# Moving the input statistics behind the row shifts, and forming the three variances on GpSimd

## The chip, the cores and the metric

One core of a Trainium2 chip runs the whole program. The metric is the device time of one execution in microseconds (us); several executions are timed and their median is given. One further execution is taken by the hardware profiler, and all rows below come from it.

## What is computed

The block takes 16 batches `b` of 128 tokens by 128 features. Cut to what matters here:

```
q  = layernorm(x)                              # mean, variance over 128 features; 1/sqrt(v + eps)
x1 = x + tanh(g0) * attention(q, memory)       # 16 heads of size 8, keys masked
z  = layernorm(x1)
x2 = x1 + tanh(g1) * moe(z)                    # 16 experts, best 4; moe begins with an RMS norm of z
```

The layer norm of x needs a mean and one scale per token: `1/sqrt((v + eps) * 8)`, the 8 being the head size. The layer norm of x1 needs a mean and two scales: `1/sqrt(v + eps)`, and the layer norm joined with the RMS norm behind it, `1/sqrt((1 + eps) * v + eps * eps)`. Each of the three is formed as a variance term and then a power of -0.5. These three variance terms are "the three variances of each batch".

## The kernel before, in words

There are two stages. In the first one (about 11 to 133 us of the span) the program runs through steps 0 to 18, one step per batch, software pipelined and written out (`run_batches`): step b forms the softmax weights of batch b, the largest logits (row maxima) of batch b+1, the transposed queries and keys of batch b+2, the input norm of batch b+3, the weighted values and x1 of batch b-1, the token norm of batch b-2, and the routing of batch b-3. In the second stage the 64 pairs of a group of four batches and an expert go through matmuls, gates and a second product.

Nothing reorders the work at run time. Each engine has one in-order list of instructions written by hand, and semaphores join the lists. What matters of one step b:

- VectorE (`step` at L851): row maxima 0 (`maxima`, L690), `keys_lo` (L683), maxima 1, `token_norm(b-2)` (L675, which waits for GpSimd's `rs2_ready`), maxima 2, `statistics(b+3)` (L650, bn_stats of the input), maxima 3, `shift_rows` (L697 and L699, which turn the maxima into two extra rows of the query), `moments(b+3)` (L656, bn_aggr), `query_variance(b+3)` (L660), `evacuate_q2` (L738, which waits until TensorE has transposed the shifted query), `denominators`, `attention`, `add_attention` (L705, L709, L717: x1 of batch b-1), `token_statistics` (L722), `normalise(b+3)` (L667, which waits for `rs1_ready`), `token_moments` (L728, bn_aggr), `token_variances` (L733). Then maxima 0 of the next step.
- GpSimd (`step` at L408): `norms(b-2)` (L359, power of -0.5 of a 128x2 tile), `query_lo(b+2)` (L372), `keys_constant(b+2)` (L378), `rescaling(b-2)` (L366 and L367), `tokens_lo(b-3)` (L384), `query_scale(b+3)` (L354, power of a 128x1 tile). The `query_scale` calls of batches 0 to 2 run ahead of the loop.
- TensorE (`step` at L1069): shifted logits 0 and 1 (L996) mixed with logits 0 and 1 (L975), the token transpose (L1031), weighted values for units 0 and 1 (L1011, which wait for `x1_ready`), four matmuls of `keep_clock` (L1051), logits 2, shifted logits 2, weighted values 2 and 3, logits 3, shifted logits 3, three more `keep_clock`, the transposes of keys and queries (L964), of the attention (L1020) and of the shifted query (L985, which waits for `q2_ready` of L699), and the routing product (L1035). Logits 2 and 3 wait until maxima 0 and 1 have been read, because they use the same two PSUM banks.
- ScalarE: exponentials (L479), PSUM copies (among them L474, the transposed keys and queries), the query in half precision (L462) and the residual (L510).

The statistics, `query_variance` and `normalise` of a batch exist in steps 0 to 12 (b+3 < 16); `token_norm` and GpSimd's `norms` exist in steps 2 to 17, `token_moments` and `token_variances` in steps 1 to 16; the row maxima end with step 14. `largest_gates(0)`, `gate_logits(0)` and `softmax_gates(0)` of the routing stand on VectorE in steps 16, 15 and 17.

Of the kernel before, what the change touches and what calls it, by code (L numbers as in the profile page):

```python
# [15 lines left out]
ALU = mybir.AluOpType  # L16
# [6 lines left out]
B, S, D = 16, 128, 128  # L23
H, DH = 16, 8
# [4 lines left out]
LIMIT, ALPHA, EPS = 7.0, 1.702, 1e-5  # L29
# [21 lines left out]
def flamingo_block(nc, x, ctx_mem, seq_len, g_xattn, g_ffn, key_bias, norm_scale, wg, bg, w1, b1, w2, b2, out):  # L51
# [4 lines left out]
    with ExitStack() as stack:  # L56
        def sb(name, shape, dt=F32):
            return stack.enter_context(nc.sbuf_tensor(name, shape, dt))
# [4 lines left out]
        def sems(names):  # L63
            return [sem(n) for n in names.split()]

        def ring(name, shape, dt=F32, slots=2):
            return [sb(f"{name}{p}", shape, dt) for p in range(slots)]
# [18 lines left out]
        idf = sb("idf", [S, S])  # L86
        idh = sb("idh", [S, S], F16)
        neg_half = sb("neg_half", [S, 2])
        var_scale = sb("var_scale", [S, 2])
        var_shift = sb("var_shift", [S, 2])  # L90
        iota_i = sb("iota_i", [S, 1], I32)
        iota_f = sb("iota_f", [S, 1])
        sel = sb("sel", [D, E, I], F16)
# [26 lines left out]
        mv1 = ring("mv1_", [S, 2])  # L120
        rs1 = ring("rs1_", [S, 2])
# [11 lines left out]
        mv2 = ring("mv2_", [S, 2])  # L133
        v2 = ring("v2_", [S, 2])
# [52 lines left out]
        st1_ready, mv1_ready, var1_ready, rs1_ready, qf_ready, qhi_ready, q_ready, khi_ready, k_ready, v_ready = sems(  # L187
            "st1_ready mv1_ready var1_ready rs1_ready qf_ready qhi_ready q_ready khi_ready k_ready v_ready")
# [3 lines left out]
        pvs_ready, attT_done, pv_done, rden_ready, att_ready, x1_ready, st2_ready, mv2_ready, var2_ready, rs2_ready = sems(  # L192
            "pvs_ready attT_done pv_done rden_ready att_ready x1_ready st2_ready mv2_ready var2_ready rs2_ready")
# [38 lines left out]
        def at(t, w=D):  # L232

            return bass.ds(t * w, w)

        def value(eng, count):

            return count if isinstance(count, int) else eng.to_reg(count)
# [7 lines left out]
        def at_step(b, n):  # L246

            return isinstance(b, int) and b == n
# [94 lines left out]
        def _(pool):  # L343
# [6 lines left out]

            def query_scale(b, par):

                pool.wait_ge(var1_ready, b + 1)
                nc.gpsimd.tensor_tensor(rs1[par][:, 1:2], rs1[par][:, 0:1], neg_half[:, 0:1], ALU.pow).then_inc(rs1_ready, 1)  # L354

            def norms(b, par):

                pool.wait_ge(var2_ready, b + 1)
                nc.gpsimd.tensor_tensor(rs2[par][:, :], v2[par][:, :], neg_half[:, :], ALU.pow).then_inc(rs2_ready, 1)  # L359

# [34 lines left out]
            for b in range(2):  # L395
                query_scale(b, b)
# [241 lines left out]
        def _(dve):  # L638
# [9 lines left out]
            def statistics(b, half, par):  # L648
                dve.wait_ge(x_in[par], 16 * (half + 1))
                nc.vector.bn_stats(st1[par][:, :], xall[:, at(b)]).then_inc(st1_ready, 1)  # L650

            def moments(b, par):
                count = value(dve, b + 1)
                dve.wait_ge(dve_const, 1)
                dve.wait_ge(st1_ready, count)
                nc.vector.bn_aggr(mv1[par][:, :], st1[par][:, :]).then_inc(mv1_ready, 1)  # L656

            def query_variance(b, par):
                dve.wait_ge(mv1_ready, b + 1)
                nc.vector.tensor_scalar(rs1[par][:, 0:1], mv1[par][:, 1:2], EPS, float(DH), ALU.add, ALU.mult).then_inc(var1_ready, 1)  # L660
# [17 lines left out]
            def keys_lo(b, par):  # L678

                dve.wait_ge(khi_ready, b + 1)  # L680
                if early(b, 2):
                    nc.vector.tensor_copy(kst[par][:, :, 3 * DH:4 * DH], kx[:, bass.ds(b, 1), :].to_broadcast([S, H, DH]))
                nc.vector.scalar_tensor_tensor(kst[par][:, :, 2 * DH:3 * DH], heads(call[:, bass.ds(b * 2 * D, D)]),  # L683
                                               some_valid[:, bass.ds(b, 1)], kst[par][:, :, 0:DH], ALU.mult,
                                               ALU.subtract).then_inc(k_ready, 1)

            def maxima(b, par, i):

                dve.wait_ge(max_done, NB * b + i + 1)
                nc.vector.tensor_reduce(p_mx[:, max_row(i):H:NB], p_max[i % 2][:, :].rearrange("p (j s) -> p j s", s=S),  # L690
                                        AX_X, ALU.max).then_inc(max_read, 1)
# [10 lines left out]
            def denominators(b, par):  # L702

                dve.wait_ge(attT_done, b + 1)
                nc.vector.reciprocal(rden[par][:, :], p_att[:, :, DH]).then_inc(rden_ready, 1)  # L705
# [21 lines left out]
                dve.wait_ge(st2_ready, count)  # L727
                nc.vector.bn_aggr(mv2[par][:, :], st2[par][:, :]).then_inc(mv2_ready, 1)  # L728

            def token_variances(b, par):  # L730

                dve.wait_ge(mv2_ready, b + 1)
                nc.vector.scalar_tensor_tensor(v2[par][:, :], var_scale[:, :], mv2[par][:, 1:2], var_shift[:, :], ALU.mult,  # L733
                                               ALU.add).then_inc(var2_ready, 1)

            def evacuate_q2(b, par):
                dve.wait_ge(q2T_done, b + 1)
                nc.vector.tensor_copy(q2T[par][:, :, :].rearrange("p j s -> p (j s)"), p_q2T[:, 0:N]).then_inc(q2T_ready, 1)  # L738
# [17 lines left out]
            def largest_gates(part):  # L756
                r, batches = PARTS[part], range(B)[PARTS[part]]
                shape = [S, len(batches), E]
                dve.wait_ge(lg_ready, part + 1)
                for b in batches:  # L760
                    last = nc.vector.max(top8[:, b, :], lg[:, b, 0:E])
                link(last)
                nc.vector.tensor_tensor(below[:, r, :], lg[:, r, 0:E], top8[:, r, 0:1].to_broadcast(shape),
                                        ALU.subtract).then_inc(below_ready, 1)
                link(nc.vector.tensor_copy(top4[:, r, 0:TOP], top8[:, r, 0:TOP]))
                for b in batches:
                    last = nc.vector.match_replace(marked[:, b, :], top4[:, b, :], lg[:, b, :], BIG)
                link(last)
# [18 lines left out]
                    dve.wait_ge(gate_rows_ready, 1)  # L787
                nc.vector.tensor_copy(gT[0:2 * E, n * S:(n + count) * S], p[0:2 * E, 0:count * S]).then_inc(gT_ready, 1)

            for k in range(2):  # L790
                nc.vector.memset(var_scale[:, k:k + 1], (1.0, 1.0 + EPS)[k])
                nc.vector.memset(var_shift[:, k:k + 1], (EPS, EPS * EPS)[k])
            nc.vector.memset(neg_half[:, :], -0.5).then_inc(dve_const, 1)

            link(nc.vector.memset(kx[:, :, :], 0.0))
# [55 lines left out]
            def step(b, half, par, exists):  # L851

                if at_step(b, B):
                    largest_gates(0)
                if exists(1):
                    maxima(b + 1, 1 - par, 0)
                if exists(2):
                    keys_lo(b + 2, par)
                if exists(1):
                    maxima(b + 1, 1 - par, 1)  # L860
                if exists(-2):
                    token_norm(b - 2, par)
                if at_step(b, B - 1):
                    gate_logits(0)
                if at_step(b, B + 1):
                    softmax_gates(0)
                if exists(1):
                    maxima(b + 1, 1 - par, 2)
                if exists(3):
                    statistics(b + 3, half + 1 + par, 1 - par)  # L870
                if exists(1):
                    maxima(b + 1, 1 - par, 3)
                    shift_rows(b + 1, 1 - par)
                if exists(3):
                    moments(b + 3, 1 - par)
                if exists(3):
                    query_variance(b + 3, 1 - par)
                if exists(1):
                    evacuate_q2(b + 1, 1 - par)
                if exists(-1):  # L880
                    denominators(b - 1, 1 - par)
                if exists(-1):
                    attention(b - 1, 1 - par)
                    add_attention(b - 1, 1 - par)
                if exists(-1):
                    token_statistics(b - 1, 1 - par)
                if exists(3):
                    normalise(b + 3, 1 - par)
                if exists(-1):
                    token_moments(b - 1, 1 - par)  # L890
                    token_variances(b - 1, 1 - par)
                if at_step(b, B + 1):
                    for e in range(EARLY_EXPERTS // 2):
                        expert_lo(e)
                if at_step(b, B + 2):
                    for m in range(2):
                        evacuate_gates(m)

            run_batches(dve, step)

            gate_logits(1)
# [304 lines left out]
```

## Time and profile before

| what | value |
|---|---|
| median of 3 runs | 277.88 us (277.26 to 281.78) |
| the profiled execution | 279.87 us |
| its span, first to last instruction | 277.9 us |
| busy, TensorE / VectorE / ScalarE / GpSimd | 85% / 83% / 74% / 50% |
| mean granted TensorE clock | 0.95 of 2.4 GHz |

In the rows, PE is TensorE, PEld its weight load, DVE is VectorE, ACT is ScalarE, POOL is GpSimd. A timeline row gives start (us), duration (us), engine, line, operation, tiles written and read with their shapes, and a count. A bracket at its end says how long the engine had been idle before the row and which instruction released it. An engine starts an instruction before the one ahead of it has fully ended, so starts, not ends, are what is subtracted.

### The profile page before, as it was taken

To read this page: it belongs to the slowest core of one execution; us is meant where nothing else is said; L and a number is where in the kernel's file an instruction comes from. 1 tells how busy PE (TensorE), PEld (TensorE's weight loads), DVE (VectorE), ACT (ScalarE), POOL (GpSimd) and SP (SyncE) were. 2 spreads that over 40 slices of the span, in tenths; PEclk is the share of its full clock that TensorE was granted. 3 is DMA by queue.
4 is the path that set the end of the run, shared out by engine and by line. 5 is a ranking of instruction groups with operands and counts; after the bars stand their busy time and mean duration, and the time that the engine had idled before them with its cause. 6 is when DMAs were issued, how large, how long until landed. Compare 5 with 4: busy or idle time off the path is not lost.

```text
span 277.9 us, 5952 instructions
## 1 busy us (share of the span) xinstructions
PE 237.4 (85%) x2023; PEld 120.9 (44%) x2023; DVE 231.4 (83%) x604; ACT 206.3 (74%) x417; POOL 138.0 (50%) x202
## 2 busy tenths in 40 slices
PE   0579888888888888483979999999999999999982
PEld 0335545555555555352524433344444444444430
DVE  5864899989999998558799999979997898988981
ACT  3544788888888887443879885888888879878870
POOL 2951344444444443133457776645654655655561
PEclk9999999999999999555699999999999999999999
DMA  3557900000000000000039564453533464853201
GB/s 66 169 141 187 334 24 2 4 4 0 2 2 4 4 0 2 0 4 0 10 87 144 83 118 126 141 142 113 153 126 141 119 153 137 146 134 122 69 0 38
DMA packets 19021, 22.59 MB, mean 81 GB/s; under 512 B 2816, under 2 KB 11312, under 8 KB 18992
## 3 DMA queue, kind: packets, MB, share of 16 engines
q1 hardware_dynamic: 18416, 22.21, 31.3%
q8 instruction: 16, 0.26, 0.4%
q14 instruction: 13, 0.11, 0.1%
q10 hardware_dynamic: 576, 0.01, 0.1%
HBM read 21.03 MB, written 1.18 MB: 80 GB/s over the span
## 4 chain that ended last, share of the span: by engine, by line
PE 42%; DVE 39%; issue 8%; POOL 6%; ACT 3%; DMA 1%; POOLq 0%; DVEq 0%; ACTq 0%
PE bank L1110 10%; PE bank L1112 10%; PE bank L1111 10%; DVE bank L690 10%; DVE bank L918 4%; DVE q2T L738 2%; PE bank L985 2%; PE bank L1011 2%; POOL hidl L434 2%; PE bank L1051 2%; DVE x1s L717 2%; DVE gated L923 2%; DVE bank L709 2%; POOL sel L404 1%; DVE xn L675 1%
## 5 line engine op out<-in xcount | busy, mean ns | idle before, releaser
L434 POOL TENSOR_TENSOR hidl<-hid,hidh 128x512 f16<-128x512 f32 x64 | 73.4, 1159 | 54.5 <-ACT hidh L581 54.5
L1110 PE MATMUL bank<-xh,w1h 128*128 128x512 f16 x128 | 49.3, 385 | 1.8 <-DVE hid L938 1.8
L581 ACT ACTIVATE hidh<-hid 128x512 f16<-128x512 f32 x64 | 40.0, 626 | 13.9 <-DVE hid L938 13.5
L1111 PE MATMUL bank<-xh,w1l 128*128 128x512 f16 x128 | 49.0, 383 | 0.0
L1112 PE MATMUL bank<-xl,w1h 128*128 128x512 f16 x128 | 49.0, 383 | 0.0
L479 ACT ACTIVATE prob<-bank 128x512 f32<-128x512 f32 x64 | 38.0, 593 | 14.6 <-PE bank L996 14.3
L690 DVE TENSOR_REDUCE bank<-bank 128x4 f32<-128x512 f32 x64 | 43.7, 689 | 3.9 <-PE bank L975 3.9
L614 ACT ACTIVATE bank<-bank,b1a 128x512 f32<-128x512 f32 x56 | 36.6, 654 | 8.2 <-PE bank L1112 7.9
L928 DVE SCALAR_TENSOR_TENSOR gated<-bank,call 128x512 f32<-128x512 f32 x56 | 38.1, 681 | 1.4 <-ACT bank L614 1.4
L918 DVE TENSOR_SCALAR bank<-bank,b1b 128x512 f32<-128x512 f32 x46 | 34.5, 749 | 0.0
L938 DVE SCALAR_TENSOR_TENSOR hid<-bank,gated 128x512 f32<-128x512 f32 x46 | 31.8, 691 | 1.6
L359 POOL TENSOR_TENSOR rs<-v,neg_half 128x2 f32<-128x2 f32 x16 | 11.2, 700 | 39.9 <-DVE v L733 39.9
L1051 PE MATMUL bank<-idh 128*128 128x512 f16 x98 | 28.4, 410 | 0.0
L996 PE MATMUL bank<-q2T,kqT 29*128 29x128 f16 x256 | 22.7, 233 | 5.7 <-DVE q2T L738 5.7
L1110 PE MATMUL bank<-hidh,w2h 128*128 128x512 f16 x64 | 24.4, 381 | 3.0 <-POOL hidl L434 2.9
L1011 PE MATMUL bank<-prob,vst 128*32 128x128 f32 x512 | 23.2, 306 | 2.7 <-issue 1.0
L1111 PE MATMUL bank<-hidh,w2l 128*128 128x512 f16 x64 | 24.3, 379 | 0.0
L1112 PE MATMUL bank<-hidl,w2h 128*128 128x512 f16 x64 | 24.3, 379 | 0.0
L354 POOL TENSOR_TENSOR rs<-rs,neg_half 128x1 f32<-128x1 f32 x16 | 8.8, 551 | 30.2 <-DVE rs L660 30.1
L975 PE MATMUL bank<-kqT 27*128 27x128 f16 x256 | 21.1, 232 | 2.5 <-DVE bank L690 1.4
L1110 PEld LDWEIGHTS bank<-xh,w1h 128*128 128x128 f16 x128 | 12.8, 100 | 20.4 <-DVE hid L938 3.4
L474 ACT ACTIVATE kqT<-bank 128x1024 f16<-128x1024 f16 x16 | 16.4, 1024 | 7.0 <-PE bank L964 7.0
(137 smaller groups left out, 433.4 us busy)
## 6 DMA issues: line engine op xcount, KB each, us to landing
call<-gates_dram SPq DMA_DIRECT2D x56, 256.0 KB, 3.4
call<-in_ctx_dram SPq DMA_DIRECT2D x16, 128.0 KB, 2.2
w1f<-in_L_ffn_w_dram SPq DMA_DIRECT2D x1, 2048.0 KB, 9.9
xall<-in_x_dram SPq DMA_DIRECT2D x16, 64.0 KB, 2.2
out_dram<-outb SPq DMA_DIRECT2D x4, 256.0 KB, 3.7
gates_dram<-gate_rows SPq DMA_DIRECT2D x16, 8.0 KB, 1.4
b2r<-in_L_ffn_b_dram SPq DMA_DIRECT2D x2, 8.0 KB, 3.0
len_i<-in_itok_Bx_dram ACTq DMA_DIRECT2D x1, 8.0 KB, 3.1
```

Source lines behind the costliest of these rows:

```text
L434: nc.gpsimd.tensor_tensor(hidl[e % HID_SLOTS][:, :], hid[k % RING][:, :], hidh[e % HID_SLOTS][:, :], ALU.subtract).then_inc(hidl_ready, 1)
L479: nc.scalar.activation(prob[par][:, i, :, :].rearrange("p j s -> p (j s)"), p_exp[i % 2][:, :], ACT.Exp).then_inc(prob_ready, 1)
L581: nc.scalar.activation(hidh[e % HID_SLOTS][:, :], hid[k % RING][:, :], ACT.Copy).then_inc(hidh_ready, 1)
L614: nc.scalar.activation(target[:, :], p_ha(k)[:, :], ACT.Silu, bias=b1a[:, e:e + 1], scale=ALPHA / W_SCALE).then_inc(silu_ready, 1)
L690: nc.vector.tensor_reduce(p_mx[:, max_row(i):H:NB], p_max[i % 2][:, :].rearrange("p (j s) -> p j s", s=S), AX_X, ALU.max).then_inc(max_rea ...
L918: nc.vector.tensor_scalar(p_hb(k)[:, :], p_hb(k)[:, :], b1b[:, e:e + 1], W_SCALE * (1.0 - LIMIT), ALU.add, ALU.max).then_inc(lin_ready, 1)
L928: nc.vector.scalar_tensor_tensor(gated[par][:, :], p_ha(k)[:, :], SILU_CAP, gates, ALU.min, ALU.mult).then_inc(gated_ready, 1)
L938: nc.vector.scalar_tensor_tensor(hid[k % RING][:, :], p_hb(k)[:, :], W_SCALE * (1.0 + LIMIT), gated[par][:, :], ALU.min, ALU.mult).then_in ...
L1051: nc.tensor.matmul(p_spare, idh[:, :], idh[:, :].unsqueeze(1).to_broadcast([S, NB, S]), start=True, stop=True)
L1110: nc.tensor.matmul(dst, wh, ah, start=start, stop=False)
L1111: nc.tensor.matmul(dst, wl, ah, start=False, stop=False)
L1112: return nc.tensor.matmul(dst, wh, al, start=False, stop=stop)
```

## The change

The four constants in `var_scale` and `var_shift` go away with their memsets. `query_variance` is no longer called in VectorE's step (the three calls ahead of the loop stay); `query_scale` on GpSimd forms that variance itself from batch 3 on. `token_variances` is gone; `norms` on GpSimd forms the two variances with two tensor_scalar instructions ahead of its power. `statistics` moves from between maxima 2 and maxima 3 to behind `shift_rows`.

```diff
@@ GpSimd
             def query_scale(b, par):
+                if b >= 3:
+                    pool.wait_ge(mv1_ready, b + 1)
+                    nc.gpsimd.tensor_scalar(rs1[par][:, 0:1], mv1[par][:, 1:2], EPS, float(DH), ALU.add, ALU.mult).then_inc(var1_ready, 1)
                 pool.wait_ge(var1_ready, b + 1)
                 nc.gpsimd.tensor_tensor(rs1[par][:, 1:2], rs1[par][:, 0:1], neg_half[:, 0:1], ALU.pow).then_inc(rs1_ready, 1)

             def norms(b, par):
+                pool.wait_ge(mv2_ready, b + 1)
+                for k in range(2):
+                    last = nc.gpsimd.tensor_scalar(v2[par][:, k:k + 1], mv2[par][:, 1:2], (1.0, 1.0 + EPS)[k],
+                                                   (EPS, EPS * EPS)[k], ALU.mult, ALU.add)
+                last.then_inc(var2_ready, 1)
                 pool.wait_ge(var2_ready, b + 1)
                 nc.gpsimd.tensor_tensor(rs2[par][:, :], v2[par][:, :], neg_half[:, :], ALU.pow).then_inc(rs2_ready, 1)
@@ VectorE
-            def token_variances(b, par):
-
-                dve.wait_ge(mv2_ready, b + 1)
-                nc.vector.scalar_tensor_tensor(v2[par][:, :], var_scale[:, :], mv2[par][:, 1:2], var_shift[:, :], ALU.mult,
-                                               ALU.add).then_inc(var2_ready, 1)
@@ VectorE, ahead of the loop
-            for k in range(2):
-                nc.vector.memset(var_scale[:, k:k + 1], (1.0, 1.0 + EPS)[k])
-                nc.vector.memset(var_shift[:, k:k + 1], (EPS, EPS * EPS)[k])
@@ VectorE, step
-                if exists(3):
-                    statistics(b + 3, half + 1 + par, 1 - par)
                 if exists(1):
                     maxima(b + 1, 1 - par, 3)
                     shift_rows(b + 1, 1 - par)
                 if exists(3):
+                    statistics(b + 3, half + 1 + par, 1 - par)
                     moments(b + 3, 1 - par)
-                if exists(3):
-                    query_variance(b + 3, 1 - par)
...
                     token_moments(b - 1, 1 - par)
-                    token_variances(b - 1, 1 - par)
```

## Rows read from the trace of the kernel before

**Rows 1.** The page: shares of the chain that ended last.

```profile
PE 42%; DVE 39%; issue 8%; POOL 6%; ACT 3%; DMA 1%; POOLq 0%; DVEq 0%; ACTq 0%
```

**Rows 2.** Timeline of VectorE, one whole step.

```profile
64.40 0.69 DVE L690 TENSOR_REDUCE bank<-bank 128x4 f32<-128x512 f32 x1
65.00 0.34 DVE L683 SCALAR_TENSOR_TENSOR kst<-call,some_valid,kst 128x128 f16<-128x128 f32 x1
...
65.86 0.35 DVE L675 TENSOR_SCALAR xn<-x1s,mv,rs 128x128 f32<-128x128 f32 x1
...
66.73 0.28 DVE L650 BATCH_NORM_STATS2 st<-xall 128x6 f32<-128x128 f32 x1
66.93 0.68 DVE L690 TENSOR_REDUCE bank<-bank 128x4 f32<-128x512 f32 x1
...
67.90 0.23 DVE L699 SCALAR_TENSOR_TENSOR qst<-qst,bank 128x16 f16<-128x16 f16 x1
68.00 0.17 DVE L656 BATCH_NORM_AGGREGATE mv<-st 128x2 f32<-128x6 f32 x1
...
68.62 0.43 DVE L738 COPY q2T<-bank 128x512 f16<-128x512 f16 x1 [0.26 <-PE bank L985]
...
70.18 0.33 DVE L667 TENSOR_SCALAR qf<-xall,mv,rs 128x128 f32<-128x128 f32 x1
70.42 0.17 DVE L728 BATCH_NORM_AGGREGATE mv<-st 128x2 f32<-128x6 f32 x1
70.63 0.22 DVE L733 SCALAR_TENSOR_TENSOR v<-var_scale,mv,var_shift 128x2 f32<-128x2 f32 x1
70.77 0.69 DVE L690 TENSOR_REDUCE bank<-bank 128x4 f32<-128x512 f32 x1
```

**Rows 3.** Timeline of GpSimd in the same step.

```profile
64.57 0.70 POOL L359 TENSOR_TENSOR rs<-v,neg_half 128x2 f32<-128x2 f32 x1 [1.94 <-DVE v L733]
...
65.88 0.26 POOL L366 TENSOR_SCALAR rescale<-rs,tg 128x1 f32<-128x1 f32 x1
66.11 0.34 POOL L367 TENSOR_SCALAR rescale<-mv,rs,neg_tg 128x1 f32<-128x1 f32 x1
...
68.44 0.55 POOL L354 TENSOR_TENSOR rs<-rs,neg_half 128x1 f32<-128x1 f32 x1 [1.60 <-DVE rs L660]
```

**Rows 4.** Timeline of GpSimd in step 16.

```profile
124.06 0.43 POOL L366 TENSOR_SCALAR rescale<-rs,tg 128x1 f32<-128x1 f32 x1 [0.18 <-POOL rs L359]
```

**Rows 5.** Timeline of VectorE in steps 15 and 16.

```profile
115.00 0.18 DVE L728 BATCH_NORM_AGGREGATE mv<-st 128x2 f32<-128x6 f32 x1
...
116.25 0.35 DVE L675 TENSOR_SCALAR xn<-x1s,mv,rs 128x128 f32<-128x128 f32 x1 [0.81 <-POOL rs L359]
...
124.06 0.38 DVE L763 TENSOR_TENSOR below<-lg,top 128x192 f32<-128x192 f32 x1
```

**Rows 6.** Timeline of TensorE: the end of step 1, and the step of rows 2.

```profile
29.74 0.39 PE L1020 MATMUL bank<-idf,pvs 128*128 128x128 f32 x2
30.00 0.40 PE L985 MATMUL bank<-idh,qst 128*128 128x128 f16 x4
...
64.24 1.04 PE L1051 MATMUL bank<-idh 128*128 128x512 f16 x4
65.21 0.22 PE L975 MATMUL bank<-kqT 27*128 27x128 f16 x1
...
66.12 0.22 PE L975 MATMUL bank<-kqT 27*128 27x128 f16 x1
...
67.57 0.39 PE L1020 MATMUL bank<-idf,pvs 128*128 128x128 f32 x2
68.19 0.40 PE L985 MATMUL bank<-idh,qst 128*128 128x128 f16 x4 [0.23 <-DVE qst L699]
```

**Rows 7.** Timeline of ScalarE in the same step.

```profile
69.53 0.60 ACT L479 ACTIVATE prob<-bank 128x512 f32<-128x512 f32 x1 [0.35 <-PE bank L996]
```

**Rows 8.** A window: us; busy of PE, PEld, DVE, ACT, POOL; granted clock.

```profile
137.00:138.00 1.00, 1.00 (x6) 0.39 (x4) 0.90 (x6) 0.99 (x2) 0.00 (x0) 0.85 0.10 21
```

More of the change, by code:

```diff
@@ L88, in flamingo_block @@
         neg_half = sb("neg_half", [S, 2])
-        var_scale = sb("var_scale", [S, 2])
-        var_shift = sb("var_shift", [S, 2])
         iota_i = sb("iota_i", [S, 1], I32)
```

## The prediction

> **What bounds the kernel now.** I read the chain that ended last first. TensorE and VectorE share it almost evenly, 42% and 39%, with GpSimd at 6% [rows 1], so the whole span has no single bound and each stage has to be read by itself. The change touches only the first stage, so next comes the timeline of one of its steps, VectorE first. Maxima 0 starts at 64.40 us and again at 70.77, a period of 6.37 us, and the one gap worth a name is the 0.26 us ahead of L738, where VectorE waits for the transposes of the shifted query [rows 2]. VectorE sets the step. The same step on the other engines shows how far behind they are: TensorE idles 0.23 us ahead of these transposes, waiting for VectorE's L699 [rows 6]; ScalarE idles 0.35 us ahead of the first exponentials [rows 7]; GpSimd idles 1.94 us ahead of the two-column power and 1.60 us ahead of the other [rows 3]. So VectorE instructions on the path are worth their time until TensorE's 0.2 to 0.4 us or ScalarE's 0.35 us is used up, and GpSimd looks free. But GpSimd's result comes back to VectorE as token_norm (L675), and that return path is what I size most closely.
>
> **What the change takes from VectorE.** *The statistics.* L650 starts at 66.73 and maxima 3 at 66.93 [rows 2]: taking it out from there brings maxima 3, the row shifts and the transposes 0.20 us forward. It comes back behind L699. There the next instruction starts 0.10 us after L699 (68.00 against 67.90) and L738 only 0.72 us after it [rows 2]. Statistics take 0.28 us, the aggregate behind them must wait for their end and takes 0.17: 0.10 + 0.28 + 0.03 + 0.17 = 0.58, less than 0.72. They cost nothing there, and the wait ahead of L738 covers them; without that cover they would cost at most what they save, 0.20 us. The removed query_variance (L660) stood under the same wait and saves nothing on the path.
>
> *The token variances.* L728 starts at 70.42, L733 at 70.63, maxima 0 at 70.77: 0.35 us from L728 to maxima 0 [rows 2]. Without L733 I let maxima 0 follow L728 by 0.10 us, as L656 follows L699 with nothing to wait for. That saves 0.25 us. Together 0.45 us in a step with both parts.
>
> **What GpSimd's part costs.** *Query variance.* The new bn_aggr would end 0.58 us behind L699, which itself is 0.20 earlier: 67.90 - 0.20 + 0.58 = 68.28. Then 0.08 us to GpSimd (L733 ends one period before 70.85, at 64.48, and L359 starts at 64.57), a tensor_scalar of 0.26 as L366, 0.18 for GpSimd to wait on its own result [rows 4], and the power of 0.55 [rows 3]: 69.35 us. VectorE's normalise, L667, wants it at 70.18 - 0.20 = 69.98 [rows 2]. It is hidden by 0.6 us of other VectorE work. GpSimd has nothing queued at that time: the power is the last of its step, and it idled 1.60 us ahead of it.
>
> *Token variances.* Here the chain returns sooner. From the start of L728: 0.17 for it, 0.08 to GpSimd, 0.23 from the first tensor_scalar to the second (L366 to L367), 0.26 for the second, 0.18 for the own wait, 0.70 for the power, 0.04 back to VectorE. The 0.04 comes from the tail, where nothing else is in the way: L728 at 115.00, L675 at 116.25 [rows 5], 1.25 us, of which 0.43 is L728 and L733, 0.08 and 0.70 the next two. The sum is 1.66 us. VectorE reaches L675 sooner: 0.10 to maxima 0 and 65.86 - 64.40 = 1.46 from there [rows 2], 1.56 us. So token_norm, which had waited for nothing, now waits w = 0.10 us, and maxima 2 and 3 and everything behind them in VectorE's order wait with it; TensorE's logits wait for the banks these free. Bounds for w: with instructions as short as 0.17 us (what VectorE needs for the 128x2 aggregate) and as close, 0.06 + 0.09 less, w is below zero and the wait does not exist; with both as long as L367, 0.34, w is 0.29. I take L366, the one nearest in shape and operation. Queued behind on GpSimd are query_lo, keys_constant, rescaling and tokens_lo, 0.41 us later against L728. The first two end by 65.88, where L366 starts [rows 3]; TensorE wants them behind the fourth logits (66.12) and three keep-clock matmuls of 0.24 each (four take 65.21 - 64.24), at 66.85 [rows 6]. That covers 0.97 us, so I charge nothing; without that cover it would be up to 0.41 us a step.
>
> **What is late next.** TensorE's third logits (65.21) stand behind four keep-clock matmuls (64.24), and these behind x1, at a fixed distance from L738 [rows 6]; maxima read earlier do not bring them forward. From there the fourth logits come 0.91 us later and the attention transposes at 67.57. In step 1 L985 started 0.26 us after L1020 (30.00 against 29.74), which would be 67.83 here, 0.36 before 68.19. TensorE therefore lets at most 0.36 us of the 0.45 through, and ScalarE 0.35 [rows 6, 7]. VectorE's own gain is 0.45 - 0.10 = 0.35. Three limits meet at one number, so a shorter w would bring almost nothing.
>
> **The sum.** Steps 2 to 12 have both parts: 11 x 0.35 = 3.85. Step 13 has no statistics: 0.25 - 0.10 = 0.15. In step 14, where TensorE waits for maxima 0, and in step 16, where the routing stands right behind L733, 0.25 each: 0.50. In steps 15 and 17 VectorE had nothing to do but wait for the power (0.81 us at 116.25 [rows 5]), so the longer chain shows in full: 1.66 - 1.25 = 0.41 each, a loss of 0.82. Steps 0 and 1 are set by TensorE at half clock, and the four memsets stand ahead of a DMA: zero. Sum 3.85 + 0.15 + 0.50 - 0.82 = 3.68 us. As a formula, steps 2 to 13 and the two tail steps each carry w once: gain = 5.08 - 14 w. The profiled execution is 279.87 us (span 277.9 and about 2 around it) and would become 276.2. The median of the runs is 277.88, 2 us under the profiled one; nothing in the sum scales with that difference, so I subtract the same: **274.2 us**, 1.3% faster.
>
> **The rivals.** *A, GpSimd and VectorE block each other.* At 124.06 GpSimd's L366 starts with VectorE's two-input L763 (124.06 to 124.44) and takes 0.43 instead of 0.26 us, ending 0.05 us behind it [rows 3 to 5]. The new second tensor_scalar starts 0.17 + 0.08 + 0.23 = 0.48 us after L728, and keys_lo (L683), whose two inputs both lie in SBUF, at 0.10 + 0.60 = 0.70, just as the other ends at 0.74. If VectorE wins that race, the tensor_scalar ends at 0.70 + 0.34 + 0.05 = 1.09 and token_norm starts at 1.09 + 0.18 + 0.70 + 0.04 = 2.01: w is 0.45 in the twelve steps 2 to 13 and 0.10 in the tail. 5.08 - 12 x 0.45 - 0.20 = -0.52: 0.5 us slower, 278.4. The point from which the change loses is w = 5.08 / 14 = 0.36. For it: 0.04 us of overlap by these rows. Against it: GpSimd starts 0.22 us earlier and should hold the memory first; L683 would then be the late one, by less than the slack that w leaves it. The Trainium skill (SBUF — State Buffer, Who interferes with whom) says that a VectorE instruction with two SBUF inputs contends with a GpSimd instruction that reads SBUF, and that whoever issues first blocks the other for its whole length. The row at 124.06 agrees; by that rule, taken with these starts, GpSimd goes first and A does not happen.
>
> *B, TensorE gives less.* If L985 must wait for the recorded end of L1020, 67.96 (67.57 + 0.39), only the 0.23 us of its recorded idle time is to be had [rows 6]: 11 x 0.23 - 0.17 = 2.4 us, 275.5. The row at 30.00 speaks against it, the modelled ends of matmuls make it possible.
>
> *C, small GpSimd instructions cost what its power costs,* 0.55 each [rows 3]: the chain is 0.17 + 0.08 + 1.10 + 0.18 + 0.74 = 2.27, w = 0.71, 5.08 - 9.94 = -4.9 us, 282.7. L366 speaks against it.
>
> *D, the clock.* It is at 0.85 in the window from 137 us, back from half to full while the expert matmuls already run [rows 8]. The change brings these forward by 3 to 4 us; if the clock comes back earlier or later against them, I estimate up to 1.5 us either way on top. With a favourable one: 272.6.
>
> **How the numbers follow.** Forecast 0.55 (own range 273.2 to 275.2), B 0.20, A 0.15, C 0.04, D 0.06. The range goes from D's 272.6 to just past A, 278.6, and leaves out C and outer ends of clock and measurement. 2% is 5.6 us, about what a measurement of this kernel can tell from no change. Faster by that needs 272.3: D and the lucky end of the forecast, 0.09. Slower needs 283.4: C with a bad clock, 0.03. The rest, 0.88, is within 2%.
>
> **What would show it.** Right: a period near 6.02 us in steps 2 to 12; L650 and L656 inside the wait ahead of L738, with that wait at 0.1 to 0.2; a new wait of about 0.1 us ahead of L675, released by L359; TensorE's wait ahead of L985 near zero; 1.66 us from L728 to L675 in steps 15 and 17. Wrong: tensor_scalars on GpSimd above 0.4 us, L675 waiting more than 0.36 us, or ScalarE or TensorE ending the idle time ahead of maxima 3.

## The result, and the profile after

The changed kernel takes 276.25 us (median of 20 runs, 273.9 to 277.76). The kernel before, timed in the same sets, takes 279.69 us (20 runs, 277.26 to 281.93). The ratio is 0.9888, 95% interval [0.9862, 0.9913]: 1.1% faster, a difference of 3.44 us between the medians, where 3.7 had been predicted. The predicted time itself, 274.2 us, is 2 us too low, and 276.25 lies outside the forecast's own range of 273.2 to 275.2 (inside the wide one of 272.6 to 278.6). It was reached by subtracting from the three-run median of 277.88, and executions of one kernel fall into groups some 2 us apart (before: about 277.3, 279.7 and 281.8; after: 273.9, 276.2 and 277.7), so that three runs and twenty need not have the same median. In the profiled executions the span went from 277.94 to 274.36 us, 3.58 less; 3.68 had been predicted.

The page of after, the chain that ended last, shares of the span by engine:

```profile
PE 62%; DVE 20%; POOL 6%; issue 6%; ACT 3%; DMA 1%; POOLq 0%; DVEq 0%; ACTq 0%
```

VectorE went from 39% to 20% and TensorE from 42% to 62% [rows 1]. That reads as if TensorE now set the steps. The experiments below show that it doesn't quite: the step can become 0.06 us shorter before TensorE sets it, and a chain that follows one releaser at each step can't show how near the next one is.

VectorE in one step of after. The columns are as in [rows 2], which it answers to:

```profile
62.80 0.17 DVE L734 BATCH_NORM_AGGREGATE mv<-st 128x2 f32<-128x6 f32 x1
62.89 0.67 DVE L696 TENSOR_REDUCE bank<-bank 128x4 f32<-128x512 f32 x1
63.47 0.34 DVE L689 SCALAR_TENSOR_TENSOR kst<-call,some_valid,kst 128x128 f16<-128x128 f32 x1
63.73 0.69 DVE L696 TENSOR_REDUCE bank<-bank 128x4 f32<-128x512 f32 x1
64.41 0.44 DVE L681 TENSOR_SCALAR xn<-x1s,mv,rs 128x128 f32<-128x128 f32 x1
64.77 1.28 DVE L696 TENSOR_REDUCE bank<-bank 128x4 f32<-128x512 f32 x2
66.09 0.23 DVE L703 TENSOR_SCALAR qst<-bank 128x16 f16<-128x16 f32 x1
66.35 0.23 DVE L705 SCALAR_TENSOR_TENSOR qst<-qst,bank 128x16 f16<-128x16 f16 x1
66.45 0.28 DVE L656 BATCH_NORM_STATS2 st<-xall 128x6 f32<-128x128 f32 x1
66.83 0.18 DVE L662 BATCH_NORM_AGGREGATE mv<-st 128x2 f32<-128x6 f32 x1
67.07 0.42 DVE L738 COPY q2T<-bank 128x512 f16<-128x512 f16 x1
...
68.87 0.17 DVE L734 BATCH_NORM_AGGREGATE mv<-st 128x2 f32<-128x6 f32 x1
68.96 0.67 DVE L696 TENSOR_REDUCE bank<-bank 128x4 f32<-128x512 f32 x1
```

Maxima 0 (now L696) comes again after 68.96 - 62.89 = 6.07 us, where it was 6.37. It follows the aggregate L734 by 0.09 us, where L733 used to stand between them (0.35 from L728 to maxima 0). Maxima 2 and 3 are one group without a hole, 66.09 - 64.77 = 1.32 us from the first of them to the row shifts. The statistics (L656) and the moments (L662) fill the stretch ahead of the copy L738, which is still 0.72 us behind the second row shift, as before. Only one row has grown: token_norm (L681) takes 0.44 us instead of 0.35, and it starts 0.68 us behind maxima 1 instead of 0.60. The trace lists no wait ahead of it in steps 2 to 13, since maxima 1 is recorded until 64.42; the 0.08 us is read from the starts.

GpSimd in the same step, which answers to [rows 3]:

```profile
63.07 0.45 POOL L361 TENSOR_SCALAR v<-mv 128x1 f32<-128x1 f32 x2 [1.20 <-DVE mv L734]
63.60 0.78 POOL L365 TENSOR_TENSOR rs<-v,neg_half 128x2 f32<-128x2 f32 x1
64.34 0.43 POOL L378 TENSOR_TENSOR qst<-qf,qst 128x128 f16<-128x128 f32 x1
...
67.11 0.19 POOL L353 TENSOR_SCALAR rs<-mv 128x1 f32<-128x1 f32 x1 [1.15 <-DVE mv L662]
67.39 0.55 POOL L355 TENSOR_TENSOR rs<-rs,neg_half 128x1 f32<-128x1 f32 x1
```

The chain from L734 to token_norm is 64.41 - 62.80 = 1.61 us: 0.17 for the aggregate, 0.10 to GpSimd, 0.45 for the two new tensor_scalars, 0.08 until the power starts, 0.78 for the power, 0.03 back. The prediction had 1.66. The query variance is ready at 67.94 and normalise starts at 68.63, hidden as predicted.

TensorE at the point that [rows 6] show, the attention transposes (L1013) and the shifted transposes (L978):

```profile
66.31 0.39 PE L1013 MATMUL bank<-idf,pvs 128*128 128x128 f32 x2
66.64 0.40 PE L978 MATMUL bank<-idh,qst 128*128 128x128 f16 x4
```

The 0.23 us of idle time is gone; L978 starts 0.33 us behind L1013, where 0.62 stood before, and where 0.26 is as close as they come [rows 6].

*Where the 3.58 us went.* The start of the copy L738 marks each step. Spans of the two profiled executions, between the same marks:

| stretch | before | after | gain | predicted |
|---|---|---|---|---|
| start to the copy of step 1 | 30.43 | 30.68 | -0.25 | 0 |
| steps 2 to 12, 11 periods | 70.02 | 66.83 | 3.19 | 3.85 |
| step 13 | 6.18 | 6.06 | 0.12 | 0.15 |
| step 14 | 6.63 | 5.85 | 0.78 | 0.25 |
| last copy to the first gate instruction | 16.39 | 16.66 | -0.27 | -0.57 |
| rest | 148.29 | 148.28 | 0.0 | 0 |

The steps gave less than predicted, the tail lost less, and step 14 gave 0.78 where the sum had 0.25. Most of that is the clock's. Windows of before (us; busy of PE, PEld, DVE, ACT, POOL; granted clock; DMA share; GB/s):

```profile
109.00:110.00 1.00, 0.53 (x16) 0.43 (x20) 1.00 (x3) 0.38 (x3) 0.82 (x3) 0.99 0.00 0
110.00:111.00 1.00, 1.00 (x23) 0.61 (x16) 0.86 (x3) 0.74 (x2) 0.78 (x3) 0.50 0.00 0
```

The same view of after, and of the first experiment below, e1, in which VectorE keeps the token variances:

```profile
110.00:111.00 1.00, 0.31 (x8) 0.14 (x7) 0.90 (x4) 0.67 (x2) 0.00 (x0) 0.77 0.00 0
```

```profile
114.00:115.00 1.00, 0.00 (x0) 0.00 (x0) 0.26 (x2) 0.31 (x1) 0.62 (x1) 0.70 0.00 0
```

The granted clock falls from 2.4 to 1.2 GHz at about 110.0 us before and, by the mean of 0.77, at about 110.5 after; in the four microseconds ahead of the fall TensorE had been busy 0.53 to 0.79 of each before, 0.07 to 0.87 after. Step 14 ends with the copy at 113.26 before and at 109.42 after: its last 3.3 us ran at half clock before, none of it after. e1 tells the two causes apart. Its step 14 has the instructions of before and ends at 112.12, ahead of the fall at about 114.4; it takes 5.90 us. So about 6.63 - 5.90 = 0.73 us is the clock's, and the change itself gives 5.90 - 5.85 = 0.05 there instead of 0.25. VectorE in step 14 of after shows where the rest went:

```profile
106.86 0.34 DVE L681 TENSOR_SCALAR xn<-x1s,mv,rs 128x128 f32<-128x128 f32 x1 [0.19 <-POOL rs L365]
```

Without keys_lo ahead of it VectorE reaches token_norm sooner and waits 0.19 us for GpSimd, a wait that the sum charged to steps 2 to 13 and the tail, but not to step 14.

### The profile page after: what moved, and what is told of

The parts are those of the page before. It is cut to its first block, busy times and chain, and to the rows that moved or that the text cites. A ratio compares the mean times of both kernels' runs of the same rounds, so it can differ in the third digit from the quotient of the medians.

```text
span 274.4 us, 5964 instructions
## 1 busy us (share of the span) xinstructions
PE 235.9 (86%) x2023; PEld 120.2 (44%) x2023; DVE 228.8 (83%) x571; ACT 206.3 (75%) x417; POOL 147.4 (54%) x247
## 4 chain that ended last, share of the span: by engine, by line
PE 62%; DVE 20%; POOL 6%; issue 6%; ACT 3%; DMA 1%; POOLq 0%; DVEq 0%; ACTq 0%
PE bank L1103 10%; PE bank L1105 10%; PE bank L1104 10%; PE bank L1044 9%; PE bank L1004 7%; PE bank L968 4%; DVE bank L911 4%; PE bank L989 3%; PE bank L957 2%; DVE q2T L738 2%; POOL hidl L440 2%; PE bank L978 2%; DVE gated L916 2%; POOL sel L410 1%; DVE gated L921 1%
## 5 line engine op out<-in xcount | busy, mean ns | idle before, releaser
L696 DVE TENSOR_REDUCE bank<-bank 128x4 f32<-128x512 f32 x64 | 42.4, 684 | 4.0 <-PE bank L968 3.9
L931 DVE SCALAR_TENSOR_TENSOR hid<-bank,gated 128x512 f32<-128x512 f32 x46 | 31.8, 691 | 1.6
L361 POOL TENSOR_SCALAR v<-mv 128x1 f32<-128x1 f32 x32 | 6.1, 192 | 29.0 <-DVE mv L734 28.0
L928 DVE SCALAR_TENSOR_TENSOR hid<-bank,gated 128x512 f32<-128x512 f32 x18 | 12.4, 691 | 9.0 <-ACT bank L599 8.9
```

## The experiments

"Stage" is the span from the copy of step 1 to the first gate instruction, from one profiled execution: 99.22 us before, 95.40 after. It leaves out the start (last section). It still holds step 14, which takes 5.85 to 5.90 us at full clock (6.36 in e3, with its longer chain) and 6.06 to 6.63 where the clock falls in it or ahead of it (before, e2, e6, e8, e9). "Period" is that of most of the steps 2 to 12: 6.37 before, 6.07 after; in every kernel but before and e1 one or two of these steps are 0.1 to 0.4 us longer. The ratio is to the kernel before in the same set of runs.

| run | period | stage | median (runs) | before beside it | ratio, 95% |
|---|---|---|---|---|---|
| e1_stats_only | 6.17 | 96.27 | 276.84 (10) | 279.29 | 0.9948 [0.9909, 0.9988] |
| e2_token_only | 6.25 | 97.65 | 278.04 (10) | 279.29 | 1.0001 [0.9959, 1.0043] |
| e3_two_more | 6.59 | 103.23 | 283.94 (4) | 279.29 | 1.0208 [1.0155, 1.0261] |
| e4_const_first | 6.01 | 94.74 | 275.22 (10) | 279.29 | 0.9884 [0.9847, 0.992] |
| e5_keys_late | 6.01 | 94.80 | 273.12 (4) | 279.66 | 0.9808 [0.9756, 0.986] |
| e6_qvar_dve | 6.11 | 96.45 | 276.1 (4) | 279.66 | 0.989 [0.9834, 0.9946] |
| e7_best | 6.01 | 94.52 | 274.81 (6) | 279.66 | 0.9824 [0.9774, 0.9873] |
| e8_fewer_clock | 5.91 | 93.71 | 273.62 (4) | 279.66 | 0.9803 [0.9748, 0.9857] |
| e9_tail | 6.07 | 95.44 | 276.15 (6) | 279.71 | 0.9872 [0.9824, 0.9921] |
| e10_all | 5.90 | 93.30 | 273.06 (6) | 279.71 | 0.9772 [0.9721, 0.9822] |

### The two halves apart

The first kernel keeps the statistics in their new place and the query variance on GpSimd, and gives the two token variances back to VectorE, with their function and constants as before:

```diff
@@ GpSimd, norms
-                pool.wait_ge(mv2_ready, b + 1)
-                for k in range(2):
-                    last = nc.gpsimd.tensor_scalar(v2[par][:, k:k + 1], mv2[par][:, 1:2], (1.0, 1.0 + EPS)[k],
-                                                   (EPS, EPS * EPS)[k], ALU.mult, ALU.add)
-                last.then_inc(var2_ready, 1)
@@ VectorE, step
                     token_moments(b - 1, 1 - par)
+                    token_variances(b - 1, 1 - par)
```

> One half of the change: the statistics stand behind the row shifts and GpSimd forms the query variance, while VectorE keeps the token variances. Theory (VectorE's order sets the step): 0.20 us leave each of the eleven steps 2 to 12, the period of 6.37 us becomes 6.17, the gain is 11 x 0.20 = 2.2 us, and no wait appears ahead of token_norm, as the return from GpSimd is as before. Rival (TensorE holds the transposes back, as soon as VectorE is early): the period stays above 6.25 and the gain below 1.3 us.

The second is the kernel before with the token variances alone on GpSimd:

```diff
@@ GpSimd, norms
+                pool.wait_ge(mv2_ready, b + 1)
+                for k in range(2):
+                    last = nc.gpsimd.tensor_scalar(v2[par][:, k:k + 1], mv2[par][:, 1:2], (1.0, 1.0 + EPS)[k],
+                                                   (EPS, EPS * EPS)[k], ALU.mult, ALU.add)
+                last.then_inc(var2_ready, 1)
@@ VectorE, step
-                    token_variances(b - 1, 1 - par)
```

> The other half: GpSimd forms the two token variances, the statistics and the query variance stay where they were. Theory: 0.25 us leave the step, and the later power gives back about 0.17 of it (0.08 of wait ahead of token_norm and 0.09 of a longer token_norm, as in the changed kernel), so the period is about 6.28 us; 11 x 0.09 + 0.08 + 0.5 in steps 13, 14 and 16 less 2 x 0.28 in the two tail steps leaves about 1.0 us. With the first half's 2.2 this makes the 3.3 us of the whole. Rival (the longer chain through GpSimd gives nothing back): period 6.12, gain 2.5 us or more.

The periods are 6.17 and 6.25: the statistics give 0.20 us a step, as costed; the token variances give 0.12 net. Both together gave 0.30, about the sum of the two. In e1 token_norm takes 0.34 us, waits for nothing and stands 1.25 us behind L728 in the tail; in e2 it takes 0.44 and stands 1.54 behind, while the wait ahead of L738 is the 0.26 us of before. So the return path and the longer token_norm come with the token variances. The ratio of e2 doesn't resolve its 1.57 us of stage, of which 0.57 is step 14 and so in the main the clock's (the medians differ by 1.25, the interval spans 2.3 us); its size rests on the periods.

### Is GpSimd's answer on the path, or TensorE?

Two more tensor_scalars stand ahead of the two new ones and write a tile that nobody reads; the output is the same.

```diff
@@ GpSimd, norms
                 pool.wait_ge(mv2_ready, b + 1)
+                for k in range(2):
+                    nc.gpsimd.tensor_scalar(vx[par][:, k:k + 1], mv2[par][:, 1:2], 1.0, EPS, ALU.mult, ALU.add)
                 for k in range(2):
```

> The changed kernel with two more tensor_scalars of one column on GpSimd ahead of the power, which write to a tile that nobody reads. Theory (token_norm waits for GpSimd in every step, so the chain is on the path): each costs 0.26 us in the chain; 0.52 us more in each of the twelve steps 2 to 13 and in two tail steps, period 6.07 + 0.52 = 6.59, 14 x 0.52 = 7.3 us above the changed kernel, so some 4 us slower than the kernel before. Rival (the step is set by TensorE by now, and the wait ahead of token_norm is a side show): the period grows by less than 0.35 us and the kernel is no slower than before.

GpSimd in one step of this kernel:

```profile
65.44 0.45 POOL L362 TENSOR_SCALAR vx<-mv 128x1 f32<-128x1 f32 x2 [1.21 <-DVE mv L737]
65.94 0.54 POOL L364 TENSOR_SCALAR v<-mv 128x1 f32<-128x1 f32 x2
66.57 0.70 POOL L368 TENSOR_TENSOR rs<-v,neg_half 128x2 f32<-128x2 f32 x1
```

VectorE in the same step:

```profile
65.17 0.17 DVE L737 BATCH_NORM_AGGREGATE mv<-st 128x2 f32<-128x6 f32 x1
...
65.83 0.34 DVE L692 SCALAR_TENSOR_TENSOR kst<-call,some_valid,kst 128x128 f16<-128x128 f32 x1
...
67.31 0.44 DVE L684 TENSOR_SCALAR xn<-x1s,mv,rs 128x128 f32<-128x128 f32 x1 [0.52 <-POOL rs L368]
```

The chain to token_norm is now 67.31 - 65.17 = 2.14 us, 0.53 more than in after, and the period 6.59 is 0.52 more than 6.07. What is added there comes out whole, so in after too GpSimd's answer is on the path; the rival that TensorE sets the step falls. The kernel becomes 2.1% slower than before: two instructions of 128 numbers each turn the gain into a loss, as the point of w = 0.36 said. keys_lo (L692) now starts 0.11 us ahead of the second pair, which takes 0.54 us instead of 0.45, while the power behind it takes 0.70 instead of 0.78.

### Who meets whom: two orders

In after two things run beside the new chain: keys_lo (L689, 63.47 to 63.81) is under way when the power starts at 63.60, and so is query_lo (L378, from 64.34) when token_norm starts at 64.41. The first kernel exchanges query_lo with the copy behind it, the second moves keys_lo behind maxima 1:

```diff
@@ GpSimd, step (e4)
-                    query_lo(b + 2, par)
                     keys_constant(b + 2, par)
+                    query_lo(b + 2, par)
@@ VectorE, step (e5)
-                if exists(2):
-                    keys_lo(b + 2, par)
                 if exists(1):
                     maxima(b + 1, 1 - par, 1)
+                if exists(2):
+                    keys_lo(b + 2, par)
```

> The changed kernel with two neighbours on GpSimd exchanged: keys_constant (a copy of one input, 0.29 us) right behind the power, query_lo (two inputs, 0.43 us) behind it. In the changed kernel token_norm takes 0.44 us instead of 0.35 where query_lo starts 0.07 us ahead of it, and 0.34 in step 14, which has no query_lo. Theory (GpSimd's reads hold token_norm up): with the shorter copy in that place token_norm goes back to about 0.35, and the period falls by up to 0.09 to 5.98, some 1 us. Rival (the 0.44 belongs to the operand that has only just been written, or to any GpSimd instruction): token_norm stays at 0.44 and the period at 6.07.

> The changed kernel with keys_lo moved behind maxima 1 on VectorE, so that GpSimd's power no longer starts beside it. Theory (keys_lo, with two inputs in SBUF, holds up the reads of the power, which takes 0.78 us in the changed kernel and 0.70 in step 14, without keys_lo): the power goes back to 0.70, token_norm no longer has to wait, and the period falls from 6.07 by about 0.08, to the 6.01 that TensorE allows if the longer token_norm goes too, or to about 6.0 to 6.03 otherwise. Rival (the power is long for another reason, for example the new instructions ahead of it): it stays at 0.78 and the period at 6.07.

GpSimd in e4, then VectorE in the same step:

```profile
69.09 0.77 POOL L365 TENSOR_TENSOR rs<-v,neg_half 128x2 f32<-128x2 f32 x1
69.82 0.29 POOL L384 COPY kst<-kx 128x128 f16<-128x128 f16 x1
70.07 0.46 POOL L378 TENSOR_TENSOR qst<-qf,qst 128x128 f16<-128x128 f32 x1
```

```profile
69.90 0.35 DVE L681 TENSOR_SCALAR xn<-x1s,mv,rs 128x128 f32<-128x128 f32 x1
```

With the copy in query_lo's place token_norm takes 0.35 us again, and the power stays at 0.77. GpSimd in e5, then VectorE in the same step:

```profile
63.21 0.70 POOL L365 TENSOR_TENSOR rs<-v,neg_half 128x2 f32<-128x2 f32 x1
63.88 0.43 POOL L378 TENSOR_TENSOR qst<-qf,qst 128x128 f16<-128x128 f32 x1
```

```profile
63.68 0.34 DVE L689 SCALAR_TENSOR_TENSOR kst<-call,some_valid,kst 128x128 f16<-128x128 f32 x1
63.95 0.44 DVE L681 TENSOR_SCALAR xn<-x1s,mv,rs 128x128 f32<-128x128 f32 x1
```

Here the power has started 0.47 us before keys_lo: it takes 0.70, keys_lo its 0.34, and token_norm is still at 0.44 beside query_lo. The two effects are separate and each has its cause shown: keys_lo lengthens the power when it is the earlier one, query_lo lengthens token_norm. Both kernels arrive at the same period of 6.01 (stage 94.74 and 94.80). Their medians, 275.22 and 273.12, are 2 us apart for all that, so the stages and not the medians compare them.

### The query variance

```diff
@@ GpSimd, query_scale
-                if b >= 3:
-                    pool.wait_ge(mv1_ready, b + 1)
-                    nc.gpsimd.tensor_scalar(rs1[par][:, 0:1], mv1[par][:, 1:2], EPS, float(DH), ALU.add, ALU.mult).then_inc(var1_ready, 1)
@@ VectorE, step
                     moments(b + 3, 1 - par)
+                    query_variance(b + 3, 1 - par)
```

> The changed kernel with the query variance back on VectorE behind the moved aggregate. Theory (the wait for the shifted transposes has room for the statistics and the aggregate, 0.10 + 0.38 + 0.20 after L705, but not for a third instruction): the copy of the transposes starts about 0.06 us later than it could, the period is 6.12 to 6.13 instead of 6.07, and 0.6 to 0.7 us of the gain go. Rival (the wait hides it): the period stays at 6.07.

VectorE in e6, behind the second row shift:

```profile
64.49 0.23 DVE L702 SCALAR_TENSOR_TENSOR qst<-qst,bank 128x16 f16<-128x16 f16 x1
64.58 0.28 DVE L653 BATCH_NORM_STATS2 st<-xall 128x6 f32<-128x128 f32 x1
64.97 0.18 DVE L659 BATCH_NORM_AGGREGATE mv<-st 128x2 f32<-128x6 f32 x1
65.19 0.15 DVE L663 TENSOR_SCALAR rs<-mv 128x1 f32<-128x1 f32 x1
65.26 0.41 DVE L735 COPY q2T<-bank 128x512 f16<-128x512 f16 x1
```

With three instructions in it the stretch is overfilled: the copy stands 65.26 - 64.49 = 0.77 us behind the row shift instead of 0.72, and the period is 6.11. So this third of the change, which saved nothing where it stood before, is worth 0.04 us a step once the statistics stand there.

### The tail

In steps 15 and 17 VectorE has nothing to do but wait for the power. e9 is after with the token variances of these two batches on VectorE (function and constants as before); e7 has that and both orders.

```diff
@@ GpSimd, norms
+                if b not in (B - 3, B - 1):
...
@@ VectorE, step
                     token_moments(b - 1, 1 - par)
+                    if b - 1 in (B - 3, B - 1):
+                        token_variances(b - 1, 1 - par)
```

> keys_constant ahead of query_lo, keys_lo behind maxima 1, and the token variances of batches 13 and 15 back on VectorE, where it only waits for them. Theory: period 6.00 to 6.01 (TensorE's limit), so 11 x 0.06 us below the changed kernel, and 1.25 us instead of 1.53 from the aggregate to token_norm twice in the tail, 0.56 us: together some 1.2 us below the changed kernel, 4.6 below the kernel before. Rival (the tail's loss was hidden by the routing or the clock): 0.6 us only.

> The changed kernel, with the token variances of batches 13 and 15 alone back on VectorE. Theory (in these two places VectorE has nothing to do but wait for GpSimd, so the longer chain is lost in full): 1.25 us instead of 1.53 from the aggregate to token_norm, twice, so from the last copy of the shifted transposes to the first gate instruction 0.56 us less than the 16.66 us of the changed kernel; the steps before are as in the changed kernel, 6.07. Rival (the end of the stage waits for something else, such as the weights or TensorE's half clock): that stretch stays within 0.2 us of 16.66.

VectorE in step 15 of after:

```profile
111.17 0.18 DVE L734 BATCH_NORM_AGGREGATE mv<-st 128x2 f32<-128x6 f32 x1
112.70 0.35 DVE L681 TENSOR_SCALAR xn<-x1s,mv,rs 128x128 f32<-128x128 f32 x1 [1.36 <-POOL rs L365]
```

The same place in e9:

```profile
109.50 0.18 DVE L737 BATCH_NORM_AGGREGATE mv<-st 128x2 f32<-128x6 f32 x1
109.72 0.22 DVE L742 SCALAR_TENSOR_TENSOR v<-var_scale,mv,var_shift 128x2 f32<-128x2 f32 x1
110.75 0.35 DVE L684 TENSOR_SCALAR xn<-x1s,mv,rs 128x128 f32<-128x128 f32 x1 [0.81 <-POOL rs L368]
```

1.53 us in after, 1.25 in e9: the chain loses 0.28 us in such a step. From the last copy to the first gate instruction e9 takes 16.08 us and after 16.66, so 0.58 for the two steps. Neither the median (276.15 against after's 276.25, with intervals that overlap) nor the stage (95.44 against 95.40) shows it: in this execution two steps were about 0.15 us longer than the period, and step 14 took 6.21 us instead of 5.85, with the clock down from 104.8 us. So the 0.58 us rest on the one stretch; e7 (16.09) and e10 (16.08) have it too, beside the shorter period.

### TensorE's floor

The stretches at 6.01 us look like a new limit. In e7 the two transposes, TensorE:

```profile
65.73 0.39 PE L1027 MATMUL bank<-idf,pvs 128*128 128x128 f32 x2
66.00 0.40 PE L992 MATMUL bank<-idh,qst 128*128 128x128 f16 x4
```

They are 0.27 us apart, the distance that [rows 6] show at 30.00. To see whether TensorE holds the period there, one of the four keep-clock matmuls goes, in e8 on top of both orders and in e10 on top of e7. These matmuls write a bank that the output doesn't use.

```diff
-                    keep_clock(4 if exists(2) else 0)
+                    keep_clock(3 if exists(2) else 0)
```

> Both exchanged orders, and three instead of four matmuls that only keep TensorE busy in the first place of each step (the output does not use them). Theory (with token_norm's wait gone, TensorE's list sets the step at 6.01): 0.22 us leave TensorE's list, and VectorE's own list sets the step, at about 5.93. Rival (VectorE or ScalarE is at its limit already): 6.00 to 6.01 as before. If the granted clock falls inside the stage, the theory says nothing on the time.

> Both exchanged orders, the two tail batches on VectorE and one keep-clock matmul fewer per step. Theory: the parts add up, period 5.91 and the stretch from the last copy of the shifted transposes to the first gate instruction 16.1 us; about 2.4 us below the changed kernel, 5.8 below the kernel before, at the edge of 2%. Rival (the missing matmul lets the granted clock fall sooner or rise later and gives the time back): the period inside the stage is 5.91, yet the time is no lower than with four matmuls.

TensorE in e8:

```profile
68.51 0.39 PE L1013 MATMUL bank<-idf,pvs 128*128 128x128 f32 x2
68.89 0.40 PE L978 MATMUL bank<-idh,qst 128*128 128x128 f16 x4
```

The period falls to 5.91 and the transposes are 0.38 us apart again: at 6.01 it was TensorE, and at 5.91 VectorE's list is back on the path. One matmul of 0.24 us gave 0.10. e10 has everything: 273.06 us, 0.9772 [0.9721, 0.9822], faster than the kernel before, and its interval lies below after's [0.9862, 0.9913]. Against e7, which has one matmul more a step, the intervals overlap, and the difference rests on the stages, 93.30 against 94.52. The program behind the first gate instruction takes 148.2 us in e10 and 148.3 in e7, so the missing matmul cost nothing there.

## Why the prediction was right, and where it was not

The mechanism was right in the main, but that 3.68 and 3.58 us lie so close is partly luck. By the table and e1, the change itself gave about 3.19 + 0.12 + 0.05 - 0.27 = 3.1 us of the profiled difference. The 0.73 us of clock in step 14, which the sum did not have, and the 0.25 us lost at the start, where the kernels scatter by 4 us (last section), make up the rest. How much of the 3.44 us between the medians is of that kind, no run shows.

*VectorE sets the step: right.* The two halves add up (e1, e2), and what is put on its path comes out whole (e3).

*The statistics cost nothing behind the row shifts: right.* They stand 0.10 us behind L705, end inside the stretch, and leave the copy 0.72 us behind, as before; e1 measures the 0.20 that was costed. "That wait at 0.1 to 0.2" was off: the moments end at 67.01 and the copy starts at 67.07, so no wait is listed at all.

*The query variance is hidden on GpSimd: right*; that it "saves nothing on the path" held for its old place alone (e6, 0.04 us).

*VectorE's own gain of 0.35 a step: mis-sized.* This is the term that missed, 11 x 0.35 = 3.85 against 3.19 measured. The gross saving was right: 0.20, and 0.26 at L734. The wait w was nearly right, 0.08 instead of 0.10, though by errors that cancel: GpSimd's wait for its own result is 0.08 behind a tensor_scalar, not the 0.18 that it is behind a power, and the two tensor_scalars, with constants as their scalars, take 0.45 us together (0.19 for one alone, L353), not 0.23 + 0.26; the power takes 0.78, not 0.70. What the formula lacked is token_norm itself, 0.44 instead of 0.35. So 0.46 - 0.08 - 0.09 = 0.29, against 6.37 - 6.07 = 0.30. The missing 0.66 us is 0.05 in each of the eleven steps and 0.1 more in one of them, the last, which took 6.17.

*Rival A.* The tensor_scalars were not held by keys_lo: they begin at 63.07, it starts at 63.47, and their 0.45 us is what they also take in step 14, without keys_lo. Where keys_lo does start ahead of a pair, in e3, that pair grows by 0.09 us. And the mechanism that A named exists one instruction further on in after, at the power and at token_norm, with 0.08 and 0.09 us a step instead of 0.35. The Trainium skill (SBUF — State Buffer, Who interferes with whom) says that a VectorE instruction with two SBUF inputs and a GpSimd instruction that reads SBUF contend, that a tensor_scalar can enter a mode in which it contends as well, and that whoever issues first blocks the other entirely. That the earlier one wins agrees with the rows: keys_lo first lengthens the power (after, e4), the power first is not lengthened (e5). That it blocks entirely does not: keys_lo runs for 0.21 us more when the power starts, which is only 0.08 longer; query_lo runs for 0.36 us more when token_norm starts, which is only 0.09 longer; and the copy of e4, 0.08 us earlier than token_norm, doesn't lengthen it. The row at 124.06, which the prediction counted for the rule, is 0.17 us longer beside an instruction of 0.38. The measurement decides here.

*TensorE lets at most 0.36 through: right, and rival B fell.* The floor is 6.37 - 0.36 = 6.01, which e4, e5 and e7 reach, and 0.26 to 0.27 us between the transposes is the row at 30.00 that spoke against B.

*ScalarE lets 0.35 through: wrong, without a consequence.* e8 is 0.46 below 6.37. The 0.35 us ahead of the exponentials was one of three waits of a step of ScalarE before; the 0.18 us ahead of the transposed keys and queries (L474) had room too and is not listed in e8 any more, and 0.41 ahead of L462 is left.

*"A shorter w would bring almost nothing": wrong, by the same 0.09.* Had all three limits been 0.35, it would have been so. As w and token_norm together cost 0.17, not 0.10, shortening either gave 0.06 us a step, until TensorE's floor (e4, e5).

*The tail: right in kind, mis-sized.* 0.28 a step instead of 0.41, since the own wait and the tensor_scalars were costed too high there too.

*Step 14: mis-sized.* 0.05 instead of 0.25, as token_norm waits 0.19 us there.

*Rival C* fell (0.19 a tensor_scalar, not 0.55). *Rival D*, the clock, was real in the one place that the prediction didn't look: its fall, not its return, with the 0.73 us of step 14. The return came at about 134.4 us instead of 137.3, by window means such as this one of after, 7.6 us behind the first gate instruction before and 8.4 behind it after:

```profile
134.00:135.00 1.00, 1.00 (x5) 0.41 (x4) 0.86 (x6) 1.00 (x3) 0.00 (x0) 0.78 0.08 19
```

The rest of the program took the same 148.3 us all the same, in e7 too, where the clock is back at about 130.0 us, only 5.4 behind the first gate instruction.

## What to carry to other kernels

A small operation that is moved to an idle engine is paid by its way back: cost the chain from the last input to the first reader and hold it against what the reader's engine has to do meanwhile. Then list what else starts in those tenths of a microsecond on the two engines, for the neighbours can lengthen the moved instruction and the reader itself. Where several engines' limits lie within a tenth, each shortening is cut off by the next limit, and only shortening both (here the order on one engine and one matmul on another) gets further.

## What was not expected of the hardware

A VectorE tensor_scalar of 128x128 takes 0.44 us instead of 0.35 when a two-input GpSimd instruction started 0.07 us ahead of it (after, e5), and 0.35 beside a GpSimd copy (e4).

The groups of times seem to arise at the start, where keep-clock matmuls take twice as long in some executions as in others. In the profile of before, TensorE:

```profile
25.07 1.89 PE L1051 MATMUL bank<-idh 128*128 128x512 f16 x4
```

In that of e2, TensorE:

```profile
24.39 1.04 PE L1055 MATMUL bank<-idh 128*128 128x512 f16 x4
```

The same four matmuls take 1.89 us here and 1.04 there, before any instruction that the edit of e2 changes. That is half and full speed by their durations. The windows list a granted clock of 1.00 for both stretches, but the trace's clock records begin only with the first stretch at full, at about 28.1 us in before and 23.2 in e2. The copy of step 1 then lands at 28.0 to 28.5 us in e2, e6, e8 and e9, at 30.1 to 30.7 in before, after, e3, e4, e5 and e7, and at 31.5 to 32.2 in e1 and e10. What decides when TensorE goes to full speed there was not tried and stays open, and so does whether the start alone makes the groups. Open too are the single longer steps, such as the one of 6.17 us in after and two of 6.28 and 6.16 in e7, in which VectorE starts an instruction 0.1 to 0.2 us late with nothing shown that explains it.
